# RWKV block on one core: token mix of channel mixing by ScalarE copies and GpSimd additions, bonus product on GpSimd, loop written out, new order of the steps

## The chip, the cores and the metric

One core of a Trainium2 chip runs the whole program. Its engines are TensorE (PE, matrix products into the eight PSUM banks), VectorE (DVE), ScalarE (ACT), GpSimd (POOL, which works on SBUF) and SyncE (SP, which issues the DMAs here). The engines run side by side, each works off its own list of instructions strictly in order, and they meet only at semaphores. The metric is the device time of one execution in microseconds (us), lower being better.

## The reference

Two layers of an RWKV-6 block run over `x` of 64 sequences x 64 tokens x 256 channels, 32 heads of 8 channels, all in float32. The parts that matter here:

```
# token mixing
r, k, v, w = ...                       # from token-shifted xa through small and large matrix products
out = einsum('bhs,bhst->bht', r, u * (k v^T) + s)   # u: one number per channel, s: 8x8 state of a head
s   = k v^T + w * s                    # along the 64 tokens
y   = groupnorm_per_head(out) * gn_w + gn_b
x1  = x + (y * g) @ Wo.T
# channel mixing
xc  = layernorm(x1, ln2_w, ln2_b)
sx2 = previous_token(xc) - xc          # the token before the first one comes from state
xk2 = xc + sx2 * maa_k
xr2 = xc + sx2 * maa_r
out = x1 + sigmoid(xr2 @ fWr.T) * (square(relu(xk2 @ fWk.T)) @ fWv.T)
```

The term with `u` is called the bonus: for each token it is `v` times the sum over a head's channels of `r * u * k`.

## The kernel before

An item is one tile of 8 sequences (512 tokens) of one layer; there are 2 layers x 8 tiles = 16 items. Every item goes through four stages: stage 0 (first layer norm, token shift, rank products), stage 1 (mixing of five inputs, decay, projections k, v, r, g, bonus, start of the recurrence), stage 2 (recurrence) and stage 3 (group norm, output projection, channel mixing). A **slot** holds four items at once, one in each stage; a new item enters per slot, so 19 slots run all 16 items, and 13 of them are full. Tensors lie channel by token, in two halves of 128 channels, so that a step with an argument `h` runs twice, on 128 x 512 elements each time.

What sets the order is a table of numbers per engine (`plan_pe`, `plan_act`, `plan_dve`, `plan_pool`, `plan_sp`): each row is a tick and a step, 1440 ticks make a slot, the quotient of the tick by 1440 is the stage, and the remainder sorts the rows within a slot. The ticks are no times; only their order counts. `run_slots` walks the table: slots 0 to 3 and 16 to 18 are written out, slots 4 to 15 are six turns of a hardware loop (`eng.Fori`) with two slots each. SyncE's list is written out in full.

The places that the change touches:

- **Channel mixing, stage 3.** `c_transpose` (PE, line 710) brings one half of the normed tile into the one PSUM bank `bank_f`; `c_affine` (ACT, line 942) writes `xc` with one column more per sequence for the token before; `c_before` (POOL, line 1021) subtracts neighbours into `c_two`; `c_mix_key` and `c_mix_gate` (DVE, lines 1208 and 1215) form `xk2` and `xr2`. Then PE runs `c_ffn_key` (line 720), `c_ffn_gate` (729) and `c_ffn_value` (737), each in two parts, all in `bank_f`; `c_relu_` and `c_sigmoid` (ACT), `c_square_relu` (POOL, line 1047), `c_gated_value` and `c_output` (DVE) empty it between.
- **Bonus, stage 1.** `a_ruk_` (DVE, line 1116) multiplies r from PSUM, `u` and k into `ruk`; `a_headsum` (PE, line 640) sums it over a head with a constant matrix; `a_bonus_` (DVE) multiplies by v.
- **Decay, stage 1, beside the group norm of stage 3.** PE runs `a_decay1` (line 560); ACT takes the tanh and a rounded copy (`a_decay_tanh`, `a_decay_hi`); DVE adds the remainder (`a_decay_lo`, line 1093); then PE runs `a_decay2`. `c_var_eps` (ACT) and `c_root_seed` (DVE) start the group norm's root in the same stretch.
- **Recurrence.** DVE multiplies (`b_outer`) and scans (`b_scan`), POOL multiplies the scanned state by r (`b_product`), 16 times per item each; at most four scans run ahead of their products. PE sums the products (`b_reduce`).
- **Opening.** ACT rounds the rank weights of both layers (`rank2_hi`, `rank2_l1_hi`) as they land, DVE subtracts, before the first item can go on.

Of the kernel before, what the change touches and what calls it, by code (L numbers as in the profile page):

```python
# [82 lines left out]
def build(nc, x, state, weights_a, weights_2, decay_2, weights_c, consts,  # L83
# [8 lines left out]
    with ExitStack() as ctx:  # L92
# [22 lines left out]
        root_c = sb("root_c", [P, BLK])  # L115
        xhat = sb("xhat", [P, BLK, C])
# [17 lines left out]
        ruk = sb("ruk", [P, HALVES, TOK])  # L134
        bonus = sb("bonus", [P, HALVES, TOK])
# [16 lines left out]
        xk2 = sb("xk2", [P, HALVES, TOK])  # L152
        x1 = sb("x1", [P, 2, BLK, C])
# [63 lines left out]
        a_k, a_v, a_r, a_ruk, a_ds, a_bonus = map(sem, ("a_k", "a_v", "a_r", "a_ruk", "a_ds", "a_bonus"))  # L217
        a_thg, a_gate_done = map(sem, ("a_thg", "a_gate_done"))
# [7 lines left out]
        c_tr, c_prev, c_xc, c_sx, c_xk, c_xr = map(sem, ("c_tr", "c_prev", "c_xc", "c_sx", "c_xk", "c_xr"))  # L226
# [28 lines left out]
        def run_slots(eng, plan, opening=()):  # L255
# [33 lines left out]
        def _(sp):  # L289
# [116 lines left out]
            def switch_rest(n, c):  # L406
                if n == TILES - 1:
                    sp.wait_ge(a_ruk, count(n, 2, 2))
# [37 lines left out]
            def ffn_valid(n, c):  # L446
# [56 lines left out]
        def _(pe):  # L503
# [15 lines left out]
            def a_rank1(n, c, i):  # L519


                if i == 0:
                    pe.wait_ge(a_xx, count(n, 2, 2))
                    pe.wait_ge(a_xa, count(n, 2, 2))
                else:
                    pe.wait_ge(a_ruk, count(n - 1, 2, 1))
# [105 lines left out]
            def a_proj_g(n, c, h):  # L632
                if h == 0:
                    pe.wait_ge(a_xf, count(n, 10, 2 * MG + 2))
                    pe.wait_ge(a_ruk, count(n, 2, 2))
                elif has_next(n):
                    pe.wait_ge(a_tlo, count(n + 1, 2, 1))
                a_proj(n, c, MG, "g", h, p_g)

            def a_headsum(n, c, h):  # L640

                pe.wait_ge(a_ruk, count(n, 2, h + 1))
# [4 lines left out]
                mm(in_bank_a[f"ds{h}"][:, :], K_("headsum"), ruk[:, h, :]).then_inc(a_ds, 1)  # L647
# [89 lines left out]
            def c_ffn_value(n, c, b):  # L737
# [8 lines left out]
                (720, a_transpose, 0), (784, a_transpose, 1), (1044, a_rank1, 0), (1088, a_rank1, 1),  # L746
                (1287, a_rank2_w, 0), (1289, a_rank2_w, 1), (1310, a_rank2_k, 0), (1356, a_rank2_k, 1),
                (1471, a_decay1), (1686, a_rank2_v, 0), (1830, a_rank2_v, 1), (1871, a_decay2, 0),
                (1883, a_decay2, 1), (1884, a_proj_k, 0), (1901, a_proj_k, 1), (1986, a_rank2_r, 0),
                (2001, a_rank2_r, 1), (2004, a_proj_v, 0), (2107, a_rank2_g, 0), (2111, a_proj_v, 1),  # L750
# [644 lines left out]
```

## Time and profile before

The median of three runs is 1048.13 us (1046.93 to 1048.94). The profiled execution took 1048.52 us, of which the span of the profile is 1046.7 us.

| engine | busy us | share of the span |
|---|---|---|
| PE (matmul) | 855.5 | 82% |
| DVE | 858.5 | 82% |
| POOL | 657.1 | 63% |
| ACT | 522.3 | 50% |

The second part of `c_out_proj` starts once per slot and is taken here as the slot's mark: it starts at 151.92 us for the first item and at 906.0 for the fourteenth. A busy time says how much work an engine has; a "[0.86 <-DVE x L1205]" behind a row says that the engine stood idle for 0.86 us before it and that the wait ended with an instruction of DVE at line 1205. A matmul in float32 is listed as two instructions, so a product of two 128-channel halves counts four.

### The profile page before, as it was taken

The numbers are of one execution on the slowest core, as the hardware profiler recorded it, in microseconds if no ns is written. First come the engines' busy times: TensorE is split into PE (matmuls) and PEld (weight loads), VectorE is DVE, ScalarE is ACT, GpSimd is POOL, SyncE is SP. The second block draws the span as 40 slices with busy tenths as digits, with TensorE's granted clock in tenths as the row PEclk, the third lists the DMA queues.
The fourth block names the chain that finished last, engine by engine and source line by source line (L and its number), as shares of the span: only waits on it lengthen the run. The fifth ranks groups of instructions, "written<-read, shape, count | busy, mean of one in ns | idle before, by whom it ended". The sixth has DMA issues, their size and how long they took to land.

```text
span 1046.7 us, 14949 instructions
## 1 busy us (share of the span) xinstructions
PE 855.5 (82%) x3424; PEld 436.9 (42%) x3424; DVE 858.5 (82%) x1221; ACT 522.3 (50%) x1509; POOL 657.1 (63%) x649
## 2 busy tenths in 40 slices
PE   2668798988889898889888898988898889875645
PEld 1223244444444444444444444444444444433333
DVE  2289999898989999899989999999989899884221
ACT  4435355455565555555555555454556553432220
POOL 2449676757576767768585867677575868553110
PEclk9798899999999999999999999999999999896868
DMA  8164544453544434484535454444534344321000
GB/s 273 38 169 124 148 134 131 134 146 99 151 111 138 120 105 135 133 220 125 154 91 159 121 152 120 120 128 133 146 115 143 99 127 123 125 75 46 21 0 21
DMA packets 97109, 126.93 MB, mean 121 GB/s; under 512 B 18984, under 2 KB 52264, under 8 KB 96816
## 3 DMA queue, kind: packets, MB, share of 16 engines
q1 hardware_dynamic: 97072, 126.53, 42.6%
q8 instruction: 11, 0.18, 0.1%
q14 instruction: 26, 0.21, 0.1%
HBM read 93.21 MB, written 17.54 MB: 106 GB/s over the span
## 4 chain that ended last, share of the span: by engine, by line
PE 58%; issue 12%; ACT 10%; DVE 10%; POOL 5%; DMA 2%; SPq 1%; ACTq 1%; DVEq 0%; POOLq 0%
PE bank L505 55%; ACT c_one L774 2%; ACT unused L781 2%; DVE a_in L1146 2%; POOL c_two L1025 2%; PE bank L717 1%; POOL xf L1031 1%; ACT xc L947 1%; POOL rS L1045 1%; PE bank L516 1%; DMA rS<-weights 1%; DVE xk L1211 1%; DVE S L1161 1%; DVE xf L1113 1%; DVE gate L1132 1%
## 5 line engine op out<-in xcount | busy, mean ns | idle before, releaser
L1045 POOL TENSOR_TENSOR rS<-S,r_sb 128x512 f32<-128x512 f32 x256 | 324.5, 1276 | 37.9 <-DVE S L1161 37.5
L1161 DVE TENSOR_TENSOR_SCAN S<-bank,a_in 128x512 f32<-128x512 f32 x256 | 305.6, 1210 | 1.0 <-ACT a_in L910 0.7
L505 PE MATMUL bank<-xf,wa 128*128 128x512 f32 x576 | 291.2, 635 | 15.6 <-ACT k_sb L873 6.0
L1031 POOL TENSOR_TENSOR xf<-xf,xa 128x512 f32<-128x512 f32 x160 | 187.7, 1183 | 92.5 <-DVE xf L1113 92.5
L1146 DVE TENSOR_TENSOR a_in<-bank,v_wide 128x504 f32<-128x504 f32 x256 | 169.3, 672 | 2.2 <-DMA v_wide<-v_kept 2.2
L505 PEld LDWEIGHTS bank<-xf,wa 128*128 128x128 f32 x576 | 111.5, 204 | 132.9 <-issue 115.5
L1113 DVE TENSOR_TENSOR xf<-bank,sx 128x512 f32<-128x512 f32 x160 | 105.2, 684 | 38.6 <-PE bank L505 37.8
L505 PE MATMUL bank<-t_stack,w 98*128 98x512 f32 x160 | 84.7, 579 | 13.8 <-DMA t_stack<-lo 10.7
L1049 POOL TENSOR_TENSOR c_one<-c_one 128x512 f32<-128x512 f32 x32 | 33.5, 1047 | 74.4 <-ACT c_one L952 74.4
L505 PE MATMUL bank<-xk,wc 128*128 128x512 f32 x128 | 68.2, 658 | 13.8 <-DVE xk L1211 12.2
L505 PE MATMUL bank<-wc,o_sb 128*128 128x256 f32 x256 | 65.3, 400 | 15.6 <-DVE x L1205 13.8
L505 PE MATMUL bank<-wc,c_one 128*128 128x256 f32 x256 | 63.2, 390 | 16.0 <-ACT xk L958 13.4
L1025 POOL TENSOR_TENSOR c_two<-xc 128x512 f32<-128x512 f32 x32 | 35.5, 1108 | 60.1 <-ACT xc L947 60.1
L505 PE MATMUL bank<-rS,kc 128*32 128x512 f32 x512 | 70.7, 625 | 2.9 <-POOL rS L1045 2.9
L505 PE MATMUL bank<-wc,c_two 128*128 128x256 f32 x256 | 62.8, 388 | 5.8 <-ACT xk L958 3.0
L505 PEld LDWEIGHTS bank<-wc,c_one 128*128 128x128 f32 x256 | 46.0, 189 | 39.9 <-issue 34.9
L952 ACT ACTIVATE c_one<-bank 128x512 f32<-128x512 f32 x32 | 19.1, 597 | 84.8 <-PE bank L505 84.8
L505 PEld LDWEIGHTS bank<-wc,o_sb 128*128 128x128 f32 x256 | 47.9, 197 | 30.9 <-DVE x L1205 20.5
L1227 DVE SCALAR_TENSOR_TENSOR bank<-xk,bank 128x512 f32<-128x512 f32 x32 | 22.3, 696 | 46.8 <-PE bank L505 46.8
L505 PEld LDWEIGHTS bank<-wc,c_two 128*128 128x128 f32 x256 | 46.1, 189 | 29.2 <-issue 24.2
L998 POOL TENSOR_TENSOR veps_c<-sums_c,eps_c 128x4 f32<-128x4 f32 x16 | 3.2, 202 | 86.9 <-ACT unused L789 86.9
L879 ACT COPY v_sb<-bank 128x512 f32<-128x512 f32 x32 | 18.7, 585 | 68.2 <-PE bank L505 68.2
(94 smaller groups left out, 1406.4 us busy)
## 6 DMA issues: line engine op xcount, KB each, us to landing
v_wide<-v_kept SPq DMA_DIRECT2D x256, 256.0 KB, 3.6
t_stack<-hi SPq DMA_DIRECT2D x128, 64.0 KB, 3.0
v_kept<-v_sb SPq DMA_DIRECT2D x32, 256.0 KB, 2.7
x_in<-x SPq DMA_DIRECT2D x8, 512.0 KB, 5.4
x<-x SPq DMA_DIRECT2D x8, 512.0 KB, 5.2
t_stack<-lo SPq DMA_DIRECT2D x64, 64.0 KB, 2.0
layer_out<-x SPq DMA_DIRECT2D x8, 512.0 KB, 3.3
x_in<-layer_out SPq DMA_DIRECT2D x8, 512.0 KB, 5.5
```

The source lines that it names most:

```text
L505: return pe.matmul(o, l, r, start=start, stop=stop, skip_group_check=True)
L774: act.activation(dst[:, q, :], src[:, q, :], ACT.Identity, bias=shift[:, q:q + 1], scale=rs[:, q:q + 1]).then_inc(done, 1)
L781: act.activation(unused[:, q, :], src[:, q, :], ACT.Identity, scale=-1.0 / C, accum_out=to[:, 0, q:q + 1]).then_inc(done, 1)
L952: act.activation(kk[:, h, :], bank_f[:, :], ACT.Relu).then_inc(c_relu, 1)
L1025: pool.tensor_tensor(c_two[:, h, :].rearrange("p (b t) -> p b t", t=SEQ), xc[:, h, :, :SEQ], xc[:, h, :, 1:], ALU.subtract).then_inc(c_sx, 1)
L1031: pool.tensor_tensor(o, o, xa[:, h, :, 1:], ALU.add).then_inc(a_xf, 1)
L1045: pool.tensor_tensor(rS[:, i % 8, :], S[:, i % 4, :], r_sb[:, c, i // HS, :], ALU.mult).then_inc(b_rS, 1)
L1049: pool.tensor_tensor(kk[:, h, :], kk[:, h, :], kk[:, h, :], ALU.mult).then_inc(c_kk, 1)
L1113: dve.tensor_tensor(xf[:, f % 2, h, :], in_bank_a[f"{MIX_NAMES[f]}{h}"][:, :], sx[:, h, :], ALU.mult)\
L1146: dve.tensor_tensor(cut(a_in[:, i % 4, :], 1), cut(bank_k[:, :], 0), cut(v_wide[:, i % 4, :].bitcast(F32), 0), ALU.mult).then_inc(b_a, 1)
L1161: dve.tensor_tensor_scan(S[:, i % 4, :], bank_w[:, :], a_in[:, i % 4, :], 0.0, ALU.mult, ALU.add).then_inc(b_S, 1)
L1227: dve.scalar_tensor_tensor(value, rr[:, 2 * b:2 * b + 2, :], 1.0, value, ALU.add, ALU.mult).then_inc(c_tmp, 1)
```

## The change

In channel mixing `c_before`, `c_mix_key` and `c_mix_gate` go. In their place ACT writes for each half `shifted = xc * mix` over all 520 columns and `xk2 = xc * (1 - mix)` (`c_key_parts`), then the same for `xr2` (`c_gate_parts`, into the same `shifted` buffer); POOL adds the two (`c_key_add`, `c_gate_add`) and forms `1 - mix` once per item (`c_keep_`, 128 x 4). The bonus product moves from DVE to POOL as `r_sb * k_sb`; `u` is folded by ACT into a copy of the head-sum matrix once per item (`a_bonus_weights`, two of 128 x 128). Waits on `a_ruk` that only meant "the PSUM bank of r has been read" become waits on `a_r`, ACT's copy of it. All slots are written out, and all five tables, with the three opening steps of ACT and DVE, have new numbers.

```diff
-            with eng.Fori(0, (ITEMS - 4) // 2) as i:
-                s = 2 * i + 4
-                slot((s, s - 1, s - 2, s - 3), 0)
-                slot((s + 1, s, s - 1, s - 2), 1)
...
+            for s in range(ITEMS + 3):
+                items = tuple(s - j if 0 <= s - j < ITEMS else None for j in range(4))
+                slot(items, s % 2, opening if s == 0 else ())
...
-                    pe.wait_ge(a_ruk, count(n, 2, 2))
+                    pe.wait_ge(a_r, count(n, 2, 2))
...
+                pe.wait_ge(a_hu, count(n, 2, h + 1))
                 pe.wait_ge(a_ruk, count(n, 2, h + 1))
...
-                mm(in_bank_a[f"ds{h}"][:, :], K_("headsum"), ruk[:, h, :]).then_inc(a_ds, 1)
+                mm(in_bank_a[f"ds{h}"][:, :], headsum_u[:, h, :], ruk[:, h, :]).then_inc(a_ds, 1)
...
+            def a_bonus_weights(n, c):
+
+                act.wait_ge(consts_loaded, 16)
+                act.wait_ge(wa_valid, count(n, 1, 1))
+                act.wait_ge(a_ds, count(n - 1, 2, 2))
+                for h in range(HALVES):
+                    act.activation(headsum_u[:, h, :], K_("headsum"), ACT.Copy, scale=A_("u", h, 1)).then_inc(a_hu, 1)
...
+            def c_key_parts(n, c, h):
...
+                act.activation(shifted[:, h, :, :], xc[:, h, :, :], ACT.Copy, scale=C_("mix_k", h, 1)).then_inc(c_ksh, 1)
+                act.activation(xk2[:, h, :].rearrange("p (b t) -> p b t", t=SEQ), xc[:, h, :, 1:], ACT.Copy,
+                               scale=keep_c[:, h:h + 1]).then_inc(c_kx, 1)
+
+            def c_gate_parts(n, c, h):
+                act.wait_ge(c_kx, count(n, 2, h + 1))
+                act.wait_ge(c_xk, count(n, 2, h + 1))
...
+            def c_key_add(n, c, h):
+                o = xk2[:, h, :].rearrange("p (b t) -> p b t", t=SEQ)
+                pool.wait_ge(c_ksh, count(n, 2, h + 1))
+                pool.wait_ge(c_kx, count(n, 2, h + 1))
+                pool.tensor_tensor(o, o, shifted[:, h, :, :SEQ], ALU.add).then_inc(c_xk, 1)
...
+            def a_ruk_(n, c, h):
...
+                pool.tensor_tensor(ruk[:, h, :], r_sb[:, c, h, :], k_sb[:, c, h, :], ALU.mult).then_inc(a_ruk, 1)
...
-            opening_act = ((491, decay2_hi), (972, rank2_hi), (1181, rank2_l1_hi),)
+            opening_act = ((578, decay2_hi), (851, rank2_hi), (973, rank2_l1_hi),)
```

What the tables move is shown at three places of a full slot. Line numbers of the changed kernel differ by up to 50.

First, ScalarE between the recurrence's and the group norm's work and the decay of the next item. `v_eps` is the group norm's variance plus epsilon, `bank<-bank` the tanh of the decay, `th_parts` its rounded copy, `o_sb` the squares. Before, and then after:

```order
L915 ACTIVATE y_c<-bank 128x512
L920 ACTIVATE o_sb<-y_c 128x512
L926 ACTIVATE v_eps<-bank,eps_t 128x128
L844 ACTIVATE bank<-bank 128x512
L849 CAST th_parts<-bank 128x512
```

```order
L922 ACTIVATE y_c<-bank 128x512
L927 ACTIVATE o_sb<-y_c 128x512
L787 ACTIVATE unused,sums_a<-x_in,sums_a 128x256 x4
L917 COPY a_in<-states 128x8 x2
L842 ACTIVATE bank<-bank 128x512
L847 CAST th_parts<-bank 128x512
L933 ACTIVATE v_eps<-bank,eps_t 128x128
```

The tanh and its copy now stand in front of `v_eps`; on DVE the step that takes the copy's remainder likewise now stands in front of the root's seed.

Second, ScalarE in channel mixing. `hi` and `hi_g` are copies of stage 0, `gate` belongs to stage 1, `a_in` to the recurrence; `xc` is `c_affine`, `c_one` the relu. Before, and then after:

```order
L837 CAST hi<-bank 128x512
L910 COPY a_in<-states 128x8
L947 ACTIVATE xc<-bank,wc 128x8x64
L830 ACTIVATE bank<-bank 128x128
L898 ACTIVATE gate<-bank 128x512
L840 CAST hi_g<-bank 128x128
L947 ACTIVATE xc<-bank,wc 128x8x64
L898 ACTIVATE gate<-bank 128x512
L910 COPY a_in<-states 128x8
L952 ACTIVATE c_one<-bank 128x512 x2
```

```order
L954 ACTIVATE xc<-bank,wc 128x8x64
L963 ACTIVATE shifted<-xc,wc 128x520
L964 ACTIVATE xk<-xc,keep_c 128x512
L954 ACTIVATE xc<-bank,wc 128x8x64
L963 ACTIVATE shifted<-xc,wc 128x520
L964 ACTIVATE xk<-xc,keep_c 128x512
L917 COPY a_in<-states 128x8
L971 ACTIVATE shifted<-xc,wc 128x520
L972 ACTIVATE c_two<-xc,keep_c 128x512
L828 ACTIVATE bank<-bank 128x128
```

Eight copies come in around the second `xc`, and the work of stages 0 and 1 that stood between the two `xc` now stands behind six of them.

Third, GpSimd from the second layer norm (`shift_c`) to the squares of the relu (`c_one`). Before, and then after:

```order
L1005 TENSOR_TENSOR shift_c<-sums_c,rstd_c 128x4
L1045 TENSOR_TENSOR rS<-S,r_sb 128x512
L1025 TENSOR_TENSOR c_two<-xc 128x512 x2
L1049 TENSOR_TENSOR c_one<-c_one 128x512
L1045 TENSOR_TENSOR rS<-S,r_sb 128x512
L1049 TENSOR_TENSOR c_one<-c_one 128x512
```

```order
L1032 TENSOR_TENSOR shift_c<-sums_c,rstd_c 128x4
L1070 TENSOR_TENSOR ruk<-r_sb,k_sb 128x512
L1089 TENSOR_TENSOR rS<-S,r_sb 128x512 x2
L1070 TENSOR_TENSOR ruk<-r_sb,k_sb 128x512
L1058 TENSOR_TENSOR xk<-xk,shifted 128x512 x2
L1064 TENSOR_TENSOR c_two<-c_two,shifted 128x512
L1089 TENSOR_TENSOR rS<-S,r_sb 128x512 x2
L1064 TENSOR_TENSOR c_two<-c_two,shifted 128x512
L1093 TENSOR_TENSOR c_one<-c_one 128x512 x2
```

Between the layer norm and the second square stand ten operations of 128 x 512 now, with the squares twelve, where there were four, with the squares six.

## Rows read from the trace of the kernel before

**Rows 1.** Stretches: length; busy us (count) of PE, PEld, DVE, ACT, POOL; PE clock; DMA.
```profile
93.60:151.92 58.32, 46.25 (x187) 19.76 (x185) 55.10 (x77) 26.89 (x77) 45.98 (x42) 0.94 0.51 145
151.92:209.90 57.98, 51.75 (x215) 26.92 (x215) 53.46 (x77) 32.25 (x95) 40.71 (x41) 0.97 0.46 128
...
442.03:498.97 56.94, 50.32 (x215) 25.90 (x215) 52.42 (x77) 31.98 (x95) 40.95 (x41) 1.00 0.58 164
...
673.42:731.59 58.17, 51.85 (x215) 26.66 (x215) 53.42 (x77) 32.20 (x95) 40.97 (x41) 0.97 0.44 127
...
847.81:906.00 58.19, 52.95 (x218) 27.43 (x218) 55.22 (x81) 27.50 (x82) 38.68 (x36) 1.00 0.41 119
```

**Rows 2.** Page, part 4: the chain that ended last, shares by engine.
```profile
PE 58%; issue 12%; ACT 10%; DVE 10%; POOL 5%; DMA 2%; SPq 1%; ACTq 1%; DVEq 0%; POOLq 0%
```

**Rows 3.** Timeline of TensorE, 673.4 to 731.6: start, length, line, count [idle before].
```profile
673.42 1.99 PE L505 MATMUL bank<-wc,o_sb 128*128 128x256 f32 x8 [0.86 <-DVE x L1205]
...
682.86 0.65 PE L717 MATMUL bank<-kc,c_one 128*128 128x128 f32 x4 [0.28 <-ACT c_one L774]
684.55 0.63 PE L717 MATMUL bank<-kc,c_one 128*128 128x128 f32 x4 [1.04 <-ACT xc L947]
685.02 1.88 PE L505 MATMUL bank<-xf,wa 128*128 128x512 f32 x4
...
688.38 1.98 PE L505 MATMUL bank<-xk,wc 128*128 128x512 f32 x4 [0.62 <-DVE xk L1211]
...
699.48 1.97 PE L505 MATMUL bank<-wc,c_one 128*128 128x256 f32 x8 [0.84 <-ACT xk L958]
...
707.54 0.66 PE L505 MATMUL bank<-o_sb,kc 128*32 128x128 f32 x16
...
711.98 1.51 PE L505 MATMUL bank<-th_parts,wd 128*128 128x512 f32 x4 [1.92 <-DVE th_parts L1096]
713.28 4.95 PE L505 MATMUL bank<-xf,wa 128*128 128x512 f32 x8
```

**Rows 4.** Timeline of ScalarE in the same stretch.
```profile
708.38 0.37 ACT L926 ACTIVATE v_eps<-bank,eps_t 128x128 f32<-128x128 f32 x1 [2.47 <-PE bank L505]
708.65 0.59 ACT L844 ACTIVATE bank<-bank 128x512 f32<-128x512 f32 x1
709.32 0.59 ACT L849 CAST th_parts<-bank 128x512 fp32r<-128x512 f32 x1
```

**Rows 5.** Timeline of GpSimd in the same stretch.
```profile
680.16 0.20 POOL L1005 TENSOR_TENSOR shift_c<-sums_c,rstd_c 128x4 f32<-128x4 f32 x1
...
693.80 1.04 POOL L1049 TENSOR_TENSOR c_one<-c_one 128x512 f32<-128x512 f32 x1 [0.47 <-ACT c_one L952]
```

**Rows 6.** Groups by form: busy us, mean ns of one | idle before.
```profile
L1045 POOL TENSOR_TENSOR rS<-S,r_sb 128x512 f32<-128x512 f32 x256 | 324.5, 1276 | 37.9 <-DVE S L1161 37.5
...
L1031 POOL TENSOR_TENSOR xf<-xf,xa 128x512 f32<-128x512 f32 x160 | 187.7, 1183 | 92.5 <-DVE xf L1113 92.5
...
L1025 POOL TENSOR_TENSOR c_two<-xc 128x512 f32<-128x512 f32 x32 | 35.5, 1108 | 60.1 <-ACT xc L947 60.1
...
L1211 DVE SCALAR_TENSOR_TENSOR xk<-c_two,wc,xc 128x512 f32<-128x512 f32 x32 | 23.9, 748 | 28.3 <-POOL c_two L1025 28.2
...
L1120 DVE SCALAR_TENSOR_TENSOR ruk<-bank,wa,k_sb 128x512 f32<-128x512 f32 x32 | 23.5, 734 | 4.0 <-ACT r_sb L892 4.0
...
L854 ACT ACTIVATE e_dec<-bank,wa 128x512 f32<-128x512 f32 x32 | 21.4, 674 | 0.0
...
L952 ACT ACTIVATE c_one<-bank 128x512 f32<-128x512 f32 x32 | 19.1, 597 | 84.8 <-PE bank L505 84.8
...
L947 ACT ACTIVATE xc<-bank,wc 128x512 f32<-128x512 f32 x32 | 24.9, 777 | 9.5 <-PE bank L717 9.5
```

**Rows 7.** Timeline of all engines, the opening.
```profile
17.58 1.26 ACT L982 CAST v_wide<-rS 98x1280 fp32r<-98x1280 f32 x1
...
21.96 4.74 PE L505 MATMUL bank<-xx,wa 128*128 128x512 f32 x20 [5.25 <-DVE xx L1076]
```

More of the change, by code:

```diff
@@ L115, in build @@
         root_c = sb("root_c", [P, BLK])
+        ones_c = sb("ones_c", [P, 4])
+        keep_c = sb("keep_c", [P, 4])
         xhat = sb("xhat", [P, BLK, C])
@@ L134, in build @@
         ruk = sb("ruk", [P, HALVES, TOK])
+        headsum_u = sb("headsum_u", [P, HALVES, P])
         bonus = sb("bonus", [P, HALVES, TOK])
@@ L407, in switch_rest @@
                 if n == TILES - 1:
-                    sp.wait_ge(a_ruk, count(n, 2, 2))
+                    sp.wait_ge(a_hu, count(n, 2, 2))
                     sp.wait_ge(a_m, count(n, 10, 10))
@@ L525, in a_rank1 @@
                 else:
-                    pe.wait_ge(a_ruk, count(n - 1, 2, 1))
+                    pe.wait_ge(a_r, count(n - 1, 2, 1))
                 for k in range(HALVES):
@@ L948, in c_affine @@
                                ACT.Identity, bias=C_("ln_b", h, 1), scale=C_("ln_w", h, 1)).then_inc(c_xc, 1)
+            def c_key_parts(n, c, h):
+                act.wait_ge(c_prev, count(n, 1, 1))
+                act.wait_ge(c_xc, count(n, 2, h + 1))
+                act.wait_ge(c_keep, count(n, 1, 1))
+                act.wait_ge(c_xr, count(n - 1, 2, h + 1))
+                act.wait_ge(c_tmp, count(n - 1, 2, 2))
+                act.activation(shifted[:, h, :, :], xc[:, h, :, :], ACT.Copy, scale=C_("mix_k", h, 1)).then_inc(c_ksh, 1)
[4 more added lines that the diff above has]
+                act.wait_ge(c_xk, count(n, 2, h + 1))
+                act.wait_ge(c_fr, count(n - 1, 2, 2))
+                act.activation(shifted[:, h, :, :], xc[:, h, :, :], ACT.Copy, scale=C_("mix_r", h, 1)).then_inc(c_rsh, 1)
+                act.activation(xr2[:, h, :].rearrange("p (b t) -> p b t", t=SEQ), xc[:, h, :, 1:], ACT.Copy,
+                               scale=keep_c[:, 2 + h:3 + h]).then_inc(c_rx, 1)
             def c_relu_(n, c, h):
@@ L1114, in a_mix @@
                     .then_inc(a_stt, 1)
-            def a_ruk_(n, c, h):
-                dve.wait_ge(a_k, count(n, 2, h + 1))
-                dve.wait_ge(a_ds, count(n - 1, 2, h + 1))
-                dve.wait_ge(a_r, count(n, 2, h + 1))
-                dve.scalar_tensor_tensor(ruk[:, h, :], in_bank_a[f"r{h}"][:, :], A_("u", h, 1), k_sb[:, c, h, :],
-                                         ALU.mult, ALU.mult).then_inc(a_ruk, 1)
             def a_bonus_(n, c, h):
```

151 lines of the change are left out of this document (73 added, 78 removed).

## The prediction

> **What bounds the kernel now.** I read first the busy times by stretch. From the mark of the first item to that of the fourteenth there are 13 slots, (906.00 - 151.92) / 13 = 58.0 us each; the first, one in the middle and the last are shown [rows 1]. So 754 of 1048.5 us are one repeated slot, and a change is worth 13 times what it takes from it. In the slot of 58.17 us PE is busy for 51.85, DVE for 53.42, POOL for 40.97, ACT for 32.20. Two engines are close to full, yet neither is full: PE stands idle for 6.32 us, DVE for 4.75. The second view is the chain that ended last: 58% PE, 10% each DVE and ACT, 5% POOL [rows 2]. So the end is set by PE's list, with hops over another engine wherever PE waits for a result. The third view is therefore PE's timeline in one slot [rows 3]. The waits shown there add up to 0.86 + 0.28 + 1.04 + 0.62 + 0.84 + 1.92 = 5.56 us, and 0.76 us lie in small ones. The stretch with the granted clock at 1.00 took 56.94 us with PE busy for 50.32 [rows 1]. In the others PE has about 1.5 us more work, because some products run at the lower of its two levels (1.2 instead of 2.4 GHz): behind the 1.92 us of waiting for `th_parts`, eight products take 4.95 us [rows 3] where four take 1.88. That wait, the one before the key product (0.62) and the one before the second output projection (0.86) end with DVE, whose list is the other crowded one.
>
> **What the change removes and adds, per item.** DVE loses four mixes at 0.748 and two bonus products at 0.734, in all 4.46 us [rows 6]: 53.42 becomes 48.96. POOL loses two subtractions at 1.108 and gains four additions and two products. No row shows these; the in-place mixing addition (1.183) is the nearest for the additions, the state product (1.276) for the others; the subtraction's 1.108 is the lower bound for both. I take 4 x 1.183 + 2 x 1.276 + 0.2 - 2.216 = +5.3 us: 40.97 becomes 46.2. ACT gains eight copies with a scale that is a column. They lie between the relu without a column (0.597) and the affine with two (0.777); the exponential with one, 0.674, is nearest [rows 6]. With two 128 x 128 copies at 0.37, the length of `v_eps` [rows 4], that is +6.1 us (5.5 to 7.0): 32.20 becomes 38.3. PE's work stays. All four are below 55 us, so a slot of 50.3 us is the floor that PE sets, and what counts is which waits of PE go.
>
> The Trainium skill's page "ScalarE: Activation LUTs", section "What ACT_TABLE_LOAD costs", gives an activation 186 ns + 0.833 ns per element and about 93 ns for each column operand; by that a copy is an estimated 0.706 us. The three rows step by 77 and 103 ns, which agrees; the eight copies would cost 0.26 us more by the page than by the row.
>
> **The waits of PE, one by one.**
> 1. Second output projection (0.86): its first part, DVE's residual and the second part still follow each other directly. Stays; if the residual stands behind a scan (1.2 us) it can reach 2.0. I take 1.1.
> 2. First transposition (0.28): from the end of the projection's second part, 675.41, to the transposition, 682.86, sums, norm and scaling take 7.45 us. PE now has the same kinds of products in between and one center product more, so 0.
> 3. Second transposition (1.04): it waited for the affine of the first half. A projection of 1.88 us now stands between the two. 0.
> 4. Key product (0.62). The chain: the second transposition ends 0.63 + 1.88 + 0.63 = 3.14 us after the first began; then the affine 0.78, two copies with about 0.1 of overlap 1.25, the addition 1.18, and some 0.1 us at each of four handovers: 6.7 us. PE has 0.63 + 1.88 + 0.63 + 1.88 = 5.0 us to do. The wait becomes about 1.65 us, 1.0 to 2.2 with the bounds of copy and addition. DVE, which made the second mix wait behind a gate and an outer product, is out of this chain.
> 5. Gate and value products (0.84, with some of the small waits): these waited for ACT to empty the one bank. Now every pair of neighbours there has a product of another stage between. I take 0.2; upper bound 1.2, all as before.
> 6. Decay (1.92): PE had finished the first decay product at 707.54, but the tanh started at 708.65, behind `v_eps`, which itself waited for PE's variance [rows 4]; that is 1.1 us. Then the cast ended at 709.91 and PE could go on only at 711.98, less the 0.69 us of DVE's remainder: another 1.3 us on DVE, where the root's seed stood in front. Both now stand behind. 2.4 us of delay go, 0.3 stays for chance; upper bound 1.92.
> 7. The remaining small waits: 0.4.
>
> Sum: 1.1 + 1.65 + 0.2 + 0.3 + 0.4 = 3.65 us instead of 6.32. With the decay wait its stretch at the lower clock may go (1.5 us); but the longer wait for the key could bring it back there. I take a third of it, 0.5. The slot is then 50.32 + 3.65 + 0.5 = 54.5 us. A second way: DVE's 48.96 us with its 4.75 us of idle time kept make 53.7. I keep 54.5: 3.5 us less than 58.0, times 13 = 45.5 us.
>
> **Outside the full slots.** In the opening the rounding of the second layer's weights now stands in front of the first affine. It began at 17.58 us, when these weights had landed, and lasted 1.26 [rows 7]; affine, token shift and `xx` then follow it, instead of only `xx`: about +1 us. The slot before the first mark was full of DVE work, 55.10 of 58.32 us [rows 1], and loses two bonus products: -1.5. In the last two slots channel mixing stands alone: affine, subtraction 1.11, mix 0.75 becomes affine, 1.25, 1.18: +0.5 each, with a handover. Sum +0.5 us, bounds -4 and +5.
>
> **The written-out loop.** The full slot's first half of the first period ran from written-out code, the later ones from the loop: 57.98 us against 58.17 [rows 1]. I cost it at nothing; the spread of the two, 0.2 us on twelve slots, bounds it at 2.3 us either way. The moved waits from `a_ruk` to `a_r` only come earlier. The copies of the head-sum matrix wait for the head sum of the item before, which stands ahead of them in the same slot; behind them on ACT stand a decay and the second sigmoid, for which PE has a product of 1.9 us to do: nothing. SyncE issues the head-rank copies (12 DMAs) later than before, behind the store, but still well ahead of the product that needs them: nothing, up to 1 us per slot.
>
> Forecast: 1048.5 - 45.5 + 0.5 = 1003.5 us for the profiled execution, which lay 0.4 above the median of the runs: **1003 us**. Its own range, slots of 52.8 to 56.2 us, is 980 to 1026.
>
> **Rivals.**
> - *POOL becomes the slowest list.* Place: between the second layer norm and the squares it had six operations, 14.5 us from 680.36 to 694.84 [rows 5]; it has twelve now, each behind the other, the additions waiting for ACT, and the state products of the recurrence, without which DVE's scans stop, queue behind the squares. POOL now idles for 58.17 - 40.97 = 17.2 us per slot. The point from which it decides is 58.0 - 46.2 = 11.8 us: if more idle time than that stays, the kernel is slower. Halfway between the two, 14.5, the slot is 60.7 and the time 1048.5 + 13 x 2.7 = 1084. For it: an in-order list with twelve dependent steps. Against: POOL is 5% of the chain, most of its waiting is for work that came late. The Trainium skill's "GPSIMD Engine Reference", section "4.1 Engine selection", advises against just this, additions on GpSimd instead of VectorE, as about 2x slower; the rows agree (1.183 against 0.748, with a multiplication more in the latter). Chance 0.15.
> - *The wait for the key brings PE's clock down.* The two key products, 2 x 1.9 us, then take twice as long: 3.8 us in place of the 0.5 taken above, so 54.5 + 3.3 = 57.8 us. Where half of it is hidden in the later waits, it is 56.2. The time is 1025 to 1046, the middle 1035. For it: 4.95 us for eight after the wait of 1.92. Against: the waits of 1.04 and 0.62 now, within 4 us, are followed by 1.98 us for four, which is full speed. Chance 0.13.
> - *The reordering gives back what DVE's relief brings*: a wait of some 3 us arises elsewhere, at the residual or the root, and the slot stays at 58. Time 1046 to 1050. Chance 0.06. That the change does not do what it says (nothing leaves DVE's list) is excluded by the order of the instructions.
>
> **How the numbers follow.** Forecast 0.66, the two rivals beside it 0.13 and 0.06, slower 0.15. The runs shown spread by 0.2%, about 2 us, which is what can be told from no change. Faster by more: 0.66 + 0.13 and none of the third = 0.79; within 0.2%: 0.05; slower: 0.16. The range from 976 to 1050 leaves out the slow rival and the fastest corner (slots under 52.5 us), about 0.19.
>
> **What would show it.** In the changed profile: a period of 54 to 55 us; DVE busy for 49 us in it, POOL for 46, ACT for 38; the wait of PE before the second decay product under 0.5 us and with it no half-speed products there; PE's longest wait before the key product, 1.6 us, ended by a POOL addition; copies of 0.65 to 0.72 us. The forecast is wrong if the period is above 56.5 us, if the scans on DVE wait for POOL's products, or if PE's granted clock in the full slots is below 0.95.

## The result, and the profile after

The changed kernel takes 1010.83 us (median of 4 runs, 1009.64 to 1011.45); the kernel before took 1047.53 beside it (1046.51 to 1048.94). The ratio is 0.9647, with a 95% interval of 0.9631 to 0.9664: 37 us faster. The forecast was 1003, with a range of its own of 980 to 1026. The profiled execution took 1009.64 us, with a span of 1007.8, against a span of 1046.7 before.

Below are two full slots of the changed kernel, then the first channel mixing without recurrence work beside it and what follows to the end; columns as in [rows 1].

```profile
642.07:696.76 54.69, 49.84 (x214) 26.16 (x215) 49.88 (x71) 37.84 (x105) 46.30 (x46) 1.00 0.45 135
696.76:751.45 54.69, 49.83 (x214) 26.17 (x214) 49.88 (x71) 37.80 (x105) 46.30 (x46) 1.00 0.46 136
...
911.97:1007.80 95.83, 52.38 (x164) 30.90 (x164) 14.32 (x24) 34.09 (x77) 18.31 (x23) 0.72 0.05 17
```

The slot is 54.69 us where it was 58.17 [rows 1]. PE's idle time in it fell from 6.32 to 4.85, and PE's busy time from 51.85 to 49.84, with the granted clock at 1.00 in all 13 periods: 1.5 us of the slot's gain are waits, 2.0 are PE's busy time. DVE, POOL and ACT have 49.9, 46.3 and 37.8 us of work in it. The chain that ended last reads, from part 4 of the page:

```profile
PE 49%; ACT 12%; DVE 10%; issue 9%; POOL 3%; ACTq 0%; DVEq 0%; POOLq 0%
```

It is still PE's list [rows 2]. POOL, with 5 us more of work per slot, has a smaller share than before. Next, PE's timeline in a slot, the counterpart of [rows 3]: the two transpositions, the rows that waited, and the decay.

```profile
652.26 0.60 PE L715 MATMUL bank<-kc,c_one 128*128 128x128 f32 x4
...
654.42 0.60 PE L715 MATMUL bank<-kc,c_one 128*128 128x128 f32 x4
...
658.66 1.98 PE L502 MATMUL bank<-xk,wc 128*128 128x512 f32 x4 [1.92 <-POOL xk L1058]
...
666.96 1.97 PE L502 MATMUL bank<-wc,c_two 128*128 128x256 f32 x8 [0.36 <-ACT xk L983]
669.76 1.97 PE L502 MATMUL bank<-wc,c_one 128*128 128x256 f32 x8 [0.37 <-ACT xk L983]
...
679.41 1.19 PE L502 MATMUL bank<-th_parts,wd 128*128 128x512 f32 x4
680.47 3.67 PE L502 MATMUL bank<-xf,wa 128*128 128x512 f32 x8
...
684.99 1.96 PE L502 MATMUL bank<-xf,wa 128*128 128x512 f32 x4 [0.29 <-ACT k_sb L871]
693.87 1.99 PE L502 MATMUL bank<-wc,o_sb 128*128 128x256 f32 x8 [0.44 <-DVE o_sb L1238]
696.76 1.99 PE L502 MATMUL bank<-wc,o_sb 128*128 128x256 f32 x8 [0.90 <-DVE x L1244]
702.66 1.98 PE L502 MATMUL bank<-xx,wa 128*128 128x512 f32 x4 [0.47 <-DVE xx L1122]
```

The wait at the decay is gone, and the eight products behind it take 3.67 us instead of 4.95. Both transpositions start without a wait. The key product now has the longest one, 1.92, which POOL's addition ends, and two small ones are new in every slot (0.44 and 0.47, both on DVE). The groups of the new operations, to set against [rows 6]:

```profile
L1070 POOL TENSOR_TENSOR ruk<-r_sb,k_sb 128x512 f32<-128x512 f32 x32 | 41.9, 1308 | 0.2 <-issue 0.2
L1122 DVE SCALAR_TENSOR_TENSOR xx<-sx,wa,xa 128x512 f32<-128x512 f32 x32 | 41.0, 1284 | 1.4 <-POOL sx L1045 1.4
L1058 POOL TENSOR_TENSOR xk<-xk,shifted 128x512 f32<-128x512 f32 x32 | 37.8, 1182 | 32.3 <-ACT xk L964 32.3
...
L963 ACT ACTIVATE shifted<-xc,wc 128x520 f32<-128x520 f32 x32 | 23.4, 730 | 2.9 <-ACT xc L954 0.4
...
L964 ACT ACTIVATE xk<-xc,keep_c 128x512 f32<-128x512 f32 x32 | 22.6, 707 | 0.0
```

POOL's addition takes 1182 ns, the in-place mixing addition's 1183. The copies take 707 ns with 512 columns and 730 with 520. The second row is an operation that was not changed at all: `xx` takes 1284 ns on average.

### The profile page after: what moved, and what is told of

Its sections match the earlier page's. It is cut to its first block, busy times and chain, and to the rows that moved or that the text cites. A ratio compares the mean times of both kernels' runs of the same rounds, so it can differ in the third digit from the quotient of the medians.

```text
span 1007.8 us, 13839 instructions
## 1 busy us (share of the span) xinstructions
PE 837.8 (83%) x3424; PEld 433.3 (43%) x3424; DVE 803.0 (80%) x1125; ACT 614.3 (61%) x1669; POOL 744.9 (74%) x730
## 4 chain that ended last, share of the span: by engine, by line
PE 49%; ACT 12%; DVE 10%; issue 9%; POOL 3%; ACTq 0%; DVEq 0%; POOLq 0%
PE bank L502 48%; ACT xc L954 2%; ACT shifted L963 2%; ACT xk L964 2%; DVE o_sb L1238 2%; POOL xk L1058 2%; ACT xk L983 2%; DVE x L1244 2%; DVE a_in L1185 2%; DVE S L1200 2%; DVE xf L1159 1%; DVE bank L1232 1%; ACT unused L779 1%; ACT unused L787 1%; PE bank L715 1%
## 5 line engine op out<-in xcount | busy, mean ns | idle before, releaser
L502 PE MATMUL bank<-xf,wa 128*128 128x512 f32 x576 | 273.9, 608 | 8.3 <-ACT k_sb L871 4.8
L1185 DVE TENSOR_TENSOR a_in<-bank,v_wide 128x504 f32<-128x504 f32 x256 | 167.2, 669 | 7.7 <-ACT bank L885 5.8
L502 PEld LDWEIGHTS bank<-xf,wa 128*128 128x128 f32 x576 | 104.8, 193 | 114.5 <-issue 102.9
L502 PE MATMUL bank<-xk,wc 128*128 128x512 f32 x128 | 68.4, 660 | 36.0 <-POOL xk L1058 34.5
L502 PE MATMUL bank<-wc,o_sb 128*128 128x256 f32 x256 | 68.1, 411 | 23.1 <-DVE x L1244 14.3
L502 PE MATMUL bank<-t_stack,w 98*128 98x512 f32 x160 | 76.1, 530 | 8.4 <-DMA t_stack<-lo 6.2
L1058 POOL TENSOR_TENSOR xk<-xk,shifted 128x512 f32<-128x512 f32 x32 | 37.8, 1182 | 32.3 <-ACT xk L964 32.3
L502 PE MATMUL bank<-xx,wa 128*32 128x128 f32 (+1 forms) x320 | 45.5, 361 | 16.5 <-DVE xx L1122 16.5
L502 PEld LDWEIGHTS bank<-xk,wc 128*128 128x128 f32 x128 | 23.2, 202 | 78.6 <-POOL xk L1058 46.9
L502 PE MATMUL bank<-root,kv 128*128 128x128 f32 x256 | 39.2, 301 | 15.0 <-DVE root L1224 10.2
L502 PEld LDWEIGHTS bank<-t_stack,w 98*128 98x128 f32 x160 | 30.2, 198 | 43.6 <-issue 28.1
```

Source lines behind the costliest of these rows:

```text
L502: return pe.matmul(o, l, r, start=start, stop=stop, skip_group_check=True)
L1058: pool.tensor_tensor(o, o, shifted[:, h, :, :SEQ], ALU.add).then_inc(c_xk, 1)
L1185: dve.tensor_tensor(cut(a_in[:, i % 4, :], 1), cut(bank_k[:, :], 0), cut(v_wide[:, i % 4, :].bitcast(F32), 0), ALU.mult).then_inc(b_a, 1)
```

## The experiments

All ratios are to the kernel before, timed beside the run on the same chip (1045.2 to 1046.8 us).

**The loop alone.** The slots of the kernel before, written out as in the change.

```diff
-            with eng.Fori(0, (ITEMS - 4) // 2) as i:
...
+            for s in range(ITEMS + 3):
...
```

> The kernel before with the loop over the slots written out and nothing else: each engine's list of steps, its order and every operation stay. Theory T (the gain is PE's waits, mostly the decay's and the half-speed products behind it): 1047 us, within 2 of before, the same period of 58 and the same wait of 1.9 at the decay. Rival R1 (the written-out loop, with fewer register and branch instructions, gives the gain): 1010 to 1025. Rival R2 (VectorE's list, 53.4 of 58 us busy, was the bound, and what takes work from it gives the gain): as T here.

1042.89 us, ratio 0.9968 (0.9954 to 0.9982): by the ratio 3.3 us faster. The decay still waits 1.9 us per slot, and the 13 periods are 749.6 us against 750.7. Of the 5.6 us between the two profiled spans the rest lies ahead of the first mark (1.5) and in the tail (3.0). Two periods have most of what follows the first mark: the first (57.98 us before, 56.54 here, with the clock at 0.97 and 1.00) and the one after the fourteenth mark (54.11 and 51.82, clock 0.81 and 0.87); PE's busy time is shorter there by 1.4 and 3.2. A slot in the middle, 58.1, is no shorter. R1 has a tenth of the gain.

**The decay's order alone**, in the kernel before.

```diff
-(4664, c_var_eps)      -(4375, c_root_seed)
+(4750, c_var_eps)      +(4480, c_root_seed)
```

> The kernel before with the decay's order alone: on ScalarE v_eps goes behind the decay's tanh and cast, on VectorE the root's seed goes behind the decay's remainder. T: the wait of 1.92 and the lost clock behind it (1.3) go in each of some 14 slots, 40 to 45 us off: 1003 to 1012; the wait at the decay under 0.5. R2: VectorE is as full as before, its list still sets the slot, and the wait turns up at another place: 1035 to 1048. R1: 1047.

1026.4 us, 0.9807 (0.979 to 0.9823): 20 us, between the two theories. PE's timeline in this run:

```profile
697.08 1.17 PE L505 MATMUL bank<-th_parts,wd 128*128 128x512 f32 x4 [0.34 <-DVE th_parts L1096]
699.14 3.90 PE L505 MATMUL bank<-xf,wa 128*128 128x512 f32 x8 [0.89 <-DVE xf L1113]
```

The 1.92 became 0.34, but PE's next product now waits 0.89 for `xf`, which stands in DVE's list as well. The slot is 56.28 us, at clock 1.00, with DVE busy for 52.9 of it. So the order takes the clock's loss and part of the wait, and a DVE list that is still as long takes the other part back.

**The old decay order in the changed kernel.**

```diff
-(4888, c_var_eps)      -(4411, c_root_seed)
+(4851, c_var_eps)      +(4360, c_root_seed)
```

> The changed kernel with the decay's old order put back alone (v_eps ahead of the tanh on ScalarE, the root's seed ahead of the decay's remainder on VectorE). T: the wait of about 1.9 at the decay is back, with the half-speed stretch behind it: 3.2 in each of 14 slots, 1045 to 1055. R2: VectorE has 4.5 us more to spare per slot, so most of it is hidden: 1011 to 1020. R1: 1011.

1040.52 us, 0.9939 (0.9912 to 0.9965): 30 of the 37 us are lost. In the same place:

```profile
679.86 2.56 PE L502 MATMUL bank<-xk,wc 128*128 128x512 f32 x4 [1.92 <-POOL xk L1058]
...
703.65 1.15 PE L502 MATMUL bank<-th_parts,wd 128*128 128x512 f32 x4 [1.45 <-DVE th_parts L1142]
```

The wait of 1.45 is back, although DVE has its shorter list (49.8 of 57.6 us busy). The granted clock of the slot is 0.97, and the first key product takes 2.56 us instead of 1.98. Some slots of this run had 56.1 us, most 57.6: the 1.45 are lost in each, the 1.5 of the clock in most. R2 falls here, as far as it said that DVE's relief would hide the decay.

**The new order alone**: operations, engines and loop of the kernel before. Bonus product and mixes of the old kind were put into the new DVE and POOL lists by hand, where their inputs come.

```diff
+(2508, a_ruk_, 0), (2537, a_ruk_, 1), (5491, c_mix_key, 0), (5500, c_mix_key, 1),
+(5509, c_mix_gate, 0), (5523, c_mix_gate, 1)          # DVE
```

> The kernel before, its operations on their old engines (bonus product and channel mixing's token mix on VectorE and GpSimd as before) and its hardware loop, in the changed kernel's order; the products and mixes of the old kind stand where their inputs come in that order. T: the order carries most of the gain, 1005 to 1025, VectorE 53 of a period of 55 to 56. R2: the period stays at 57 to 58 because VectorE stays at 53.4: 1035 to 1048. R1: 1047.

1066.22 us, 1.0202 (1.0173 to 1.0231), slower than before; both theories missed the time. Two waits of a slot, and DVE's row for the second:

```profile
635.08 1.96 PE L504 MATMUL bank<-xf,wa 128*128 128x512 f32 x4 [1.67 <-DVE ruk L1122]
641.32 3.62 PE L504 MATMUL bank<-xk,wc 128*128 128x512 f32 x4 [2.13 <-DVE xk L1213]
```

```profile
639.60 1.66 DVE L1213 SCALAR_TENSOR_TENSOR xk<-c_two,wc,xc 128x512 f32<-128x512 f32 x1 [1.10 <-POOL c_two L1026]
```

The decay's wait is gone here too. But PE waits for the bonus product, which reads the receptance from PSUM and so holds PE's bank, and 2.13 for the mix, which itself takes 1.66 us instead of the 0.75 of before; behind that the key product runs at 3.62 instead of 1.98. That half speed costs nothing here: in the slots where the key product behind the same wait takes 1.98, PE waits 1.34 for DVE's low ranks at the next product, and the period is 58.1 at both clocks, with PE busy for 50.0 or 51.5 us and DVE for 54.2. So the full slot is as long as before, as R2 had it. The 12 us by which the 13 periods are longer lie almost all in three of them: the first (60.17 us against 57.98), the sixth (63.09 against 56.94) and the last (58.24 against 54.83). In the sixth SyncE's fetch of the second layer's weights waits for the bonus product, the recurrence's DMAs stand behind it in SyncE's list, and DVE waits 6.07 us for one of them. What this run shows is that the order needs the moves, in the places that I chose. It isn't proof that no place for the old steps would do.

After these four I changed the theory to T2: order and moves need each other.

**The moves alone**: the changed kernel's operations, with the lists of the kernel before on all engines; the new steps were put into them by hand, on POOL as shown.

```diff
-(5437, c_keep_), (2669, a_ruk_, 0), (2691, a_ruk_, 1), (5643, c_key_add, 0), (5644, c_key_add, 1),
+(5570, c_keep_), (2641, a_ruk_, 0), (2690, a_ruk_, 1), (5653, c_key_add, 0), (5661, c_key_add, 1),
...
```

> The changed kernel's operations (token mix by ScalarE's copies and GpSimd's additions, bonus product on GpSimd, loop written out) in the order of the kernel before; the new steps stand where the old ones stood, or where their inputs come. Theory T2 (after the first four runs: order and moves need each other, the order shortens PE's waits at the decay, the moves keep VectorE's list from becoming the next wait): the decay's wait of 1.9 and the waits at both transpositions (0.3 and 1.0) stay, 1030 to 1047. R2 (work off VectorE is the gain, the order matters little): 1011 to 1025.

1101.96 us, 1.0536 (1.0489 to 1.0582). POOL's timeline in two slots, and PE's row that follows in the first:

```profile
588.24 1.27 POOL L1069 TENSOR_TENSOR ruk<-r_sb,k_sb 128x512 f32<-128x512 f32 x1 [2.90 <-ACT r_sb L900]
...
653.00 0.20 POOL L1050 TENSOR_TENSOR keep_c<-ones_c,wc 128x4 f32<-128x4 f32 x1 [6.24 <-SPq L447]
```

```profile
593.55 0.78 PE L716 MATMUL bank<-kc,c_one 128*128 128x128 f32 x4 [2.07 <-ACT c_one L773]
```

The usual slot of this run has 60.4 to 61.9 us. In it the second bonus product, which I had put ahead of the layer norm, waits 2.90 us for the copy of the receptance, and PE waits 2.07 at the first transposition, where it was 0.28. PE is busy for 52.9 to 54.4 us at a granted clock of 0.92 to 0.94, 3.0 to 4.5 more than in the changed kernel; the projection behind the transpositions, for one, takes 3.62. The second row is a single case: `c_keep_` needs the channel mixing's weights, SyncE's old list says late that they are valid, and where these change to the second layer's, POOL stood still for 6.2 us and PE waited 5.40 at the transposition; that slot took 65.08. The run is inconclusive on the moves: it shows what two operations with a late input, put ahead of the layer norm, do to an in-order list. The decay's wait was still 1.92, as T2 said.

**The channel mix put back** in the changed kernel.

```diff
-(5609, c_key_parts, 0), (5623, c_key_parts, 1), (5633, c_gate_parts, 0), (5664, c_gate_parts, 1),
-(5643, c_key_add, 0), (5644, c_key_add, 1), (5654, c_gate_add, 0), (5686, c_gate_add, 1),
+(5643, c_before, 0), (5644, c_before, 1),
+(5491, c_mix_key, 0), (5500, c_mix_key, 1), (5509, c_mix_gate, 0), (5523, c_mix_gate, 1),
```

> The changed kernel with the channel mixing's token mix put back on GpSimd's subtraction and VectorE's multiply-add, in the new order; bonus product on GpSimd as changed. T2: VectorE 3 us more per slot (53 of 55), its multiply-adds stand in a full list, so the key product waits as long as by the additions or longer, 1018 to 1035. R2: by VectorE's list alone, 1025 to 1040. A third, that the key wait of 1.92 by GpSimd is what the move costs and the old way is better in this order: 995 to 1008.

1035.32 us, 0.9889 (0.9863 to 0.9916): 24 us lost. PE's two waits in one slot, then the same place in the next one:

```profile
624.80 1.98 PE L502 MATMUL bank<-xk,wc 128*128 128x512 f32 x4 [2.58 <-DVE xk L1257]
628.12 1.10 PE L502 MATMUL bank<-ruk,headsum_u 128*128 128x512 f32 x2 [1.33 <-DVE lo_g L1143]
...
681.59 3.46 PE L502 MATMUL bank<-xk,wc 128*128 128x512 f32 x4 [2.58 <-DVE xk L1257]
```

Each wait ends with a place in DVE's list: for the key's mix PE waits 0.66 longer than for copies and additions (2.58 against 1.92), and the gate's mixes push back the low ranks, for which the head sum waits. In the next slot the key product takes 3.46, the head sum then has no wait, and the two slots are equally long:

```profile
607.70:664.49 56.79, 50.01 (x214) 26.18 (x215) 53.48 (x75) 32.73 (x97) 44.74 (x43) 1.00 0.43 130
664.49:721.27 56.78, 51.40 (x214) 26.60 (x215) 53.47 (x75) 32.73 (x97) 44.63 (x43) 0.97 0.42 131
```

So what PE loses or gains by its clock doesn't set this slot; what it waits for on DVE does. The key's mixes are also longer than before, beside POOL's products, and those are longer too:

```profile
621.46 1.62 DVE L1257 SCALAR_TENSOR_TENSOR xk<-c_two,wc,xc 128x512 f32<-128x512 f32 x1
623.60 1.15 DVE L1257 SCALAR_TENSOR_TENSOR xk<-c_two,wc,xc 128x512 f32<-128x512 f32 x1
```

```profile
622.48 3.39 POOL L1096 TENSOR_TENSOR rS<-S,r_sb 128x512 f32<-128x512 f32 x2
```

The mixes took 0.75 and 0.74 us in the kernel before, and two of these products elsewhere in this slot 2.50. Part of the 0.66 can be this and not the place; no run separates the two.

**The bonus product put back** in the changed kernel (on DVE, out of PSUM, with PE's old waits).

```diff
-pe.wait_ge(a_r, count(n - 1, 2, 1))       -POOL (2669, a_ruk_, 0), (2691, a_ruk_, 1)
+pe.wait_ge(a_ruk, count(n - 1, 2, 1))     +DVE  (2508, a_ruk_, 0), (2537, a_ruk_, 1)
```

> The changed kernel with the bonus product alone put back: on VectorE, with u as its scalar, out of the receptance's PSUM bank, and PE's waits for that bank as before; the rest as changed. T2: PE waits for the product before it may write the bank again, 1 to 1.8 in a slot as in the run of the order alone (26.7 us in 15 waits there): 1022 to 1038. R2: VectorE has 1.5 us more per slot, still 3 us short of the period: 1011 to 1018.

1062.22 us, 1.0162 (1.014 to 1.0185): 51 us lost, far above T2.

```profile
689.04 1.96 PE L502 MATMUL bank<-xf,wa 128*128 128x512 f32 x4 [1.61 <-DVE ruk L1158]
...
695.05 2.91 PE L502 MATMUL bank<-xk,wc 128*128 128x512 f32 x4 [1.90 <-POOL xk L1056]
```

The wait of 1.61 was foreseen (27.3 us in all). Not foreseen was the rest: PE is busy for 864 us instead of 838, because products at half speed follow the two waits (2.91 for the key's), and the slot is 58.06. Here the clock does count: one slot of this run, at 1.00, has 56.51. The sixth period has 62.65: SyncE's fetch of the second layer's weights waits for the bonus product here as well, and DVE stands 5.89 us for a DMA behind it. So the bonus move was not only 1.5 us off DVE. Reading the copy in SBUF frees PE's bank one step earlier. Whether it would cost less with another place on DVE wasn't run.

**Half of the key wait taken away.** In the changed kernel the first key product's first half starts with the first half of the mix.

```diff
-pe.wait_ge(c_xk, count(n, 2, 2))
+    if h == 0: pe.wait_ge(c_xk, count(n, 2, k + 1))     # inside the loop over k
```

> The changed kernel with one wait moved: the first key product's first half starts when the first half of the mix is there, and only its second half waits for the second addition. T2: the wait of 1.92 before the key product falls to about 1.0 (half of the 1.98 us that the product takes now lies beside the addition), 0.9 in each of 16 slots: 993 to 1000. Rival: ScalarE and GpSimd are as late as before, so the next waits (the gate's mix, the bonus, the second out-projection) take it: 1008 to 1011.

995.42 us, 0.9516 (0.9498 to 0.9534): 15 us faster than the change, within T2's range. The waits on POOL's addition fell from 34.5 us to 16.1 in all. PE's timeline in a slot:

```profile
651.82 1.12 PE L502 MATMUL bank<-xk,wc 128*128 128x512 f32 x2 [0.91 <-POOL xk L1059]
...
654.09 1.96 PE L502 MATMUL bank<-xk,wc 128*128 128x512 f32 x4 [0.29 <-ACT c_one L978]
```

T2 had 0.9 us in each of 16 slots. The slot gave only 0.5 (54.19 against 54.70): the wait went from 1.92 to 0.91, but the second key product now waits 0.29 for ScalarE's relu, and PE is busy for 0.2 more. Over the 13 periods that is 6.3 us. The tail has 5.8, where each of the two lone key products waits 1.66 instead of 3.65. The other 2.5 of the 14.6 between the spans lie ahead of the first mark, where the two kernels do the same. So the time agrees with T2 in part by luck.

**Three more waits.** The same split for `xx`; then the centring product behind the second transposition; then the key's mix by one copy and one DVE multiply-add.

```diff
+    pe.wait_ge(a_xx, count(n, 2, k + 1))
-(3927, c_center, 0)
+(4048, c_center, 0)
-pool.tensor_tensor(o, o, shifted[:, h, :, :SEQ], ALU.add).then_inc(c_xk, 1)
+dve.scalar_tensor_tensor(o, xc[:, h, :, :SEQ], C_("mix_k", h, 1), o, ALU.mult, ALU.add)
```

> The run with the key product's split wait, and the same split at the first rank product: its first half starts when xx's first half is there. The wait of 0.47 on xx should go (the first xx is done some 0.8 us before PE comes), the second xx is done within the 1 us of the first half: 0.4 in each of 14 to 16 slots, 987 to 991. Rival: ScalarE's list ahead of the first affine (tanh and cast of the ranks) is what the channel mixing waits for, so the key wait grows by what goes here: 994 to 997.

> The kernel of the run before this one, and on PE the first centring product of the group norm (0.97 us) put behind the second transposition and the gate projection, ahead of the key product, where PE waited 0.9. If PE's waits are the price: the centring fills the wait, 0.7 to 0.9 in each of 14 slots, 975 to 981. Rival: the chain from the transposition through ScalarE's copies moves up as PE's time does not, and the norm's chain is later by the same: 986 to 991.

> The kernel of the run before this one, and the key's mix by one ScalarE copy (x times one less mix) and one VectorE multiply-add in place of two copies and GpSimd's addition: 1.3 us less on ScalarE and 2.4 on GpSimd per slot, 1.5 more on VectorE. What is left of the key wait goes, and in the two last channel mixes 1 to 2 us each; VectorE then has 51.5 of some 52.5 busy: 968 to 978. Rival: VectorE's list is full now and sets the slot, or its multiply-adds with two inputs from SBUF collide with GpSimd's products (1.87 instead of 0.73): 980 to 995.

The first gave 989.21 us (0.9454, 0.9434 to 0.9474), as forecast; its slot is 53.74. The second gave 989.58 (0.9464, 0.9448 to 0.9479) and the third 988.23 (0.9453, 0.9438 to 0.9469): nothing, and next to nothing. The one cut the key's wait from 0.90 to 0.37, the other removed it, and each got one elsewhere, the first two rows being from the former:

```profile
695.26 0.66 PE L715 MATMUL bank<-kc,c_one 128*128 128x128 f32 x4 [0.91 <-ACT c_one L773]
...
701.87 1.12 PE L502 MATMUL bank<-xk,wc 128*128 128x512 f32 x2 [0.37 <-POOL xk L1059]
```

With the centring moved away, PE comes to the transposition 0.91 before ScalarE's norm is done: the rival's case. In the third run the key product has no wait, but the transposition still has its 0.92 and the head sum behind the key waits 0.87 for the low ranks. Its slot, 53.97, is longer by 0.2; what it gains lies in the opening and the tail.

```profile
704.73 1.10 PE L502 MATMUL bank<-ruk,headsum_u 128*128 128x512 f32 x2 [0.87 <-DVE lo_g L1130]
```

**Both of these waits taken away**: centring back in its place, the low ranks earlier.

```diff
-(4048, c_center, 0)  -(1322, a_tanh, 1), (1323, a_ranks_hi, 1)  -(5609, c_key_parts, 0)  -(1212, a_ranks_lo, 1)
+(3927, c_center, 0)  +(1287, a_tanh, 1), (1288, a_ranks_hi, 1)  +(5606, c_key_parts, 0)  +(1172, a_ranks_lo, 1)
```

> The run with the key's mix on VectorE, with the centring product back in its place ahead of the first transposition (which fills the wait of 0.92 there), and the low ranks' tanh, cast and remainder put ahead of the second affine and the gate's mix (ScalarE), and behind the first key mix (VectorE), so that the head sum does not wait 0.87 for them. If these were the waits that took the gain: no wait at the transposition, under 0.3 at the key product, none at the head sum, a period of 52.8 to 53.2 and 972 to 979. Rival: VectorE, 51.4 busy of 52.8, or ScalarE's chain sets the slot and the wait comes up in another place: 984 to 989.

990.92 us, 0.9473 (0.9456 to 0.949): the rival.

```profile
703.47 1.10 PE L502 MATMUL bank<-xk,wc 128*128 128x512 f32 x2 [0.40 <-DVE xk L1245]
704.84 1.13 PE L502 MATMUL bank<-xk,wc 128*128 128x512 f32 x2 [0.27 <-DVE xk L1245]
...
709.53 1.10 PE L502 MATMUL bank<-ruk,headsum_u 128*128 128x512 f32 x2 [0.74 <-DVE gate L1165]
```

Both waits are gone and three others on DVE stand there, 1.41 us in all. DVE's own timeline says why: from 695.75 to 717.0 its rows follow each other without an idle gap. It is busy for 50.9 of 53.95 us in the slot, but for all of this stretch.

The fastest versions are the `xx` split and the key's mix on DVE, 989 and 988 us, 2% below the change and not told apart from each other.

## Why the prediction was right, and where it was off

**The mechanism.** The prediction put the largest terms on the decay: 1.6 us of wait and 1.0 of clock per slot. Both went, and putting the decay's order back costs 30 us (2.9 per slot, 1.45 of it the wait and 1.5 the clock). That is shown. What it did not see is that the same edit alone would give only 20: it added up the waits as if each stood by itself. The decay's order alone, the centring product and the two kernels with the key's mix on DVE show that a wait removed from PE's list can come back at the next place where DVE or ACT is late; in the last of them DVE's rows in that stretch leave no room. The slots of 58.1 and 56.8 us that are the same at both clocks (new order with the old steps; mix put back) show the same from the other side: there PE's own work is not what counts.

**The sum.** The spans differ by 38.9 us. Ahead of the first mark it is -2.8 (forecast: +1 - 1.5), over 13 periods -39.0 (-45.5), in the tail +2.9 (+1.0). The -2.8 is not all the change's: in the kernel with the split key wait, which does the same up to there, the first mark is 2.5 us earlier still.

*The slot before was misread.* The prediction took 906.00 for the fourteenth mark; it was only the edge of a window [rows 1]. The mark, the start of the second part of the output projection, is at 902.64 us, so the 13 periods before were 57.75 us on average and not 58.0. This costs 3.3 of the 6.1 us by which the forecast for the profiled execution, 1003.5, was too low. Twelve of the periods had 57.99, so the 58.0 was right for the full slot; the thirteenth, in which the slots without a new item begin, had 54.83 and gained only 0.15. The new period is 54.75 on average instead of 54.5, another 3.2. The opening, 2.3 below its forecast, and the tail, 1.9 above, nearly cancel.

*The waits, by their numbers.* 1: 0.90, and 0.44 more at the projection's first half (forecast 1.1). 2, 3 and 6: none (0, 0, 0.3). 4: 1.92 (1.65, within its bounds; the prediction's own terms add up to 6.75 less 5.02, which is 1.73). From the first transposition to the key product it took 6.39 us (706.97 to 713.36; forecast 6.7), and PE had 4.47 us of its own to do there (forecast 5.0), so two errors partly cancel. 5: 0.73 (0.2). 7: 0.47 for `xx` and 0.29 for the keys (0.4). Sum 4.75 against 3.65, too low by 1.1. PE's busy time went the other way: 49.84 where floor and clock were put at 50.82. That the period came out within 0.25 us of the forecast is therefore in part luck: two errors of about 1 us cancel.

*The work.* DVE 49.88 us per slot (48.96 forecast), POOL 46.30 (46.2), ACT 37.8 (38.3). The copies are 0.707 and 0.730 us where the row gave 0.674; the Trainium skill's page "ScalarE: Activation LUTs", section "What ACT_TABLE_LOAD costs", gave an estimate of 0.706, and the copies of 512 columns agree with it.

*The term that was missing* is DVE's 0.9. It is `xx`, costed at nothing because it was not edited: 803 ns before, 1284 after. In the order before, POOL was idle while `xx` ran in the full slots. Now one of its products runs there. First the changed kernel's DVE row, then the POOL row beside it:

```profile
699.48 1.87 DVE L1122 SCALAR_TENSOR_TENSOR xx<-sx,wa,xa 128x512 f32<-128x512 f32 x1
...
701.87 0.74 DVE L1122 SCALAR_TENSOR_TENSOR xx<-sx,wa,xa 128x512 f32<-128x512 f32 x1
```

```profile
699.52 1.28 POOL L1089 TENSOR_TENSOR rS<-S,r_sb 128x512 f32<-128x512 f32 x1
...
702.05 1.43 POOL L1028 TENSOR_TENSOR rstd_c<-veps_c,mhalf 128x4 f32<-128x4 f32 x1
```

Two instructions of one kind, 1.87 us beside the 512-column product and 0.74 beside one of 4 columns. That they collide is read from the traces: every full slot of the change has this pair of times, and 14 of the 16 pairs of the kernel before, with POOL idle beside them, took 1.40 or 1.41 us together. No run changed it alone, but the runs say that it comes with the order and not with the moves: in the old order `xx` took 803 ns on average and, with the moves, 808; in the new order it took 1210 with the old steps and 1284 with the moves. The Trainium skill's "SBUF — State Buffer", section "Who interferes with whom", has the rule: a VectorE instruction with two inputs from SBUF contends with a GpSimd instruction that reads SBUF. The case agrees.

*Opening and tail.* The opening was forecast to be 1 us longer, since the rounding of the second layer's weights moved ahead of the affine. The weights landed earlier this time: it began at 15.33 us (17.58 before [rows 7]), and PE's first product at 21.27 (21.96). In the tail, two lone key products waited 3.65 and 3.66 us for POOL's addition (1.24 and 2.94 for the old mix), and the second part of the last output projection took 3.78 instead of 1.99; the +0.5 each were too little. Between the fifteenth and the sixteenth mark the granted clock was 0.70, where it had been 0.76.

*The written-out loop*, costed at nothing with 2.3 either way, gives 3.3 (1.9 to 4.8). In the two periods named above PE is busy for less at a higher clock; why, and why the opening is shorter, was not settled.

**The rivals.** POOL idles for 8.4 us per slot, below the 11.8 from which it would decide; it is not the slowest list, only the last hop before the key. The wait for the key did not bring the clock down in the changed kernel: the product behind 1.92 us runs in 1.98. In other runs the product behind the key wait took 2.56, 2.91, 3.46 or 3.62 us in some slots. The wait's length alone doesn't decide it: with the mix put back the product behind 2.58 us took 1.98 in one slot and 3.46 in the next, and with the new order alone it took 1.98 or 3.62 behind 2.13. So the rival's mechanism does exist, and what decides it stays open. The third rival, that the order gives back DVE's gain, is what the order does with a full DVE list (1066 us), not with the moves.

## What to carry to other kernels

Read a slot's waits as a chain, not as a sum: before a wait is counted as won, look whether the engines that end the next ones are idle in that stretch, not on average. Moving an operation to a slower engine can pay by what it releases (a PSUM bank, a place in a full list); look at who waits behind it, and at what will run beside it. And where an operation contracts over halves, let the first half wait only for the first half of its input: here one line came with 15 us, 6 of them in the full slots and 6 in the tail.

## What the hardware showed that was not expected

A DVE multiply-add with both inputs in SBUF took 1.87 us instead of 0.73 beside a 512-column GpSimd product, whose 1.28 us stayed as they were. In other rows GpSimd is the longer one: two of its products took 3.39 us instead of 2.50 beside two such mixes of 1.62 and 1.15. The power on GpSimd, four columns, took 1342 ns on average in the changed kernel and 1016 before, though nothing in it changed; the row above, beside the second `xx`, has 1.43 us. And the granted clock made two kinds of slot in one run, from the same list of instructions: with the old decay order put back, 56.1 or 57.6 us; with the mix put back, two kinds of PE rows in 56.8 us both.
